# A fifth buffer for pieces of the adjacency matrix, with fewer buffers behind it, in a two-layer graph kernel

**Profile.** How to read it: one execution, slowest core, us unless ns; L and a number is a source line. 1 busy time by engine, 2 the same in 40 slices (tenths; PEclk the granted TensorE clock), 3 DMA queues, 4 the chain that set the end, 5 groups by cost and what they waited for, 6 DMA issues and landing times.

```text
span 635.1 us, 6940 instructions
## 1 busy us (share of the span) xinstructions
PE 613.9 (97%) x2296; PEld 414.2 (65%) x2296; DVE 540.0 (85%) x558; ACT 345.5 (54%) x456; POOL 544.7 (86%) x281
## 2 busy tenths in 40 slices
PE   8889999999999999899999999999999999999896
PEld 5356666566466566576667667667667677776464
DVE  4899788877878999889989988998998988987694
ACT  2492866694273355756555545546546546545352
POOL 2599799399589498999989989999998899988593
PEclk9989999999989999999999999999999999999999
DMA  9998989889999899999999999739999999999971
GB/s 326 383 360 321 336 317 340 298 298 297 353 342 370 277 346 335 347 348 347 344 347 345 335 348 334 221 66 231 334 348 343 346 332 331 340 335 309 293 201 33
DMA packets 151492, 197.73 MB, mean 311 GB/s; under 512 B 5280, under 2 KB 134560, under 8 KB 151456
## 3 DMA queue, kind: packets, MB, share of 16 engines
q1 hardware_dynamic: 86176, 132.92, 64.2%
q10 hardware_dynamic: 65280, 64.36, 33.8%
HBM read 195.17 MB, written 2.10 MB: 311 GB/s over the span
## 4 chain that ended last, share of the span: by engine, by line
PE 55%; POOL 18%; DMA 13%; issue 7%; DVE 2%; ACT 2%; SPq 2%; ACTq 1%; POOLq 0%; DVEq 0%
DMA raw<-in_adj_dram 13%; PE dg L441 12%; PE dg L458 10%; POOL a_lo L848 10%; PE dg L448 9%; PE dg L447 9%; PE m_ps L364 7%; POOL at_lo L202 6%; PE m_ps L384 2%; PE m_ps L369 2%; PE m_ps L370 2%; PE m_ps L471 2%; ACTq L280 1%; SPq L322 1%; DVE turned L738 1%
## 5 line engine op out<-in xcount | busy, mean ns | idle before, releaser
L202 POOL TENSOR_TENSOR at_lo<-turned,at_hi 128x1024 fp32r<-128x1024 f32 x152 | 359.4, 2409 | 38.4 <-ACT at_hi L578 38.2
L738 DVE STREAM_TRANSPOSE turned<-raw 128x1024 f32<-128x1024 f32 x216 | 256.3, 1219 | 29.8 <-DMA raw<-in_adj_dram 22.4
L578 ACT ACTIVATE at_hi<-turned 128x1024 fp32r<-128x1024 f32 x152 | 156.3, 1055 | 112.1 <-PE dg L448 49.3
L848 POOL TENSOR_TENSOR a_lo<-raw,a_hi 128x1024 fp32r<-128x1024 f32 x62 | 146.1, 2399 | 21.6 <-ACT a_hi L539 21.3
L693 DVE TENSOR_TENSOR dg<-raw,dg 128x2048 f32<-128x2048 f32 x60 | 137.5, 2291 | 28.6 <-DMA raw<-in_adj_dram 26.6
L447 PE MATMUL dg<-at_hi,f_hi 128*128 128x512 f32 x384 | 153.2, 399 | 4.8 <-ACT at_hi L578 4.8
L448 PE MATMUL dg<-at_hi,f_lo 128*128 128x512 f32 x384 | 151.4, 394 | 0.0
L458 PE MATMUL dg<-at_lo,f_hi 128*128 128x512 f32 x384 | 145.1, 459 | 2.1 <-DVE at_lo L202 1.2
L364 PE MATMUL m_ps<-raw,h 128*128 128x512 f32 x264 | 118.4, 594 | 3.1 <-DMA raw<-in_adj_dram 1.9
L441 PE MATMUL dg<-turned,f_w 128*128 128x512 f32 x256 | 120.2, 592 | 0.0
L458 PEld LDWEIGHTS dg<-at_lo,f_hi 128*128 128x128 f32 x384 | 71.8, 189 | 44.9 <-issue 28.7
(11 more groups left out here) (55 smaller groups left out, 339.0 us busy)
## 6 DMA issues: line engine op xcount, KB each, us to landing
raw<-in_adj_dram SPq DMA_DIRECT2D x64, 1024.0 KB, 7.2
raw<-in_adj_dram ACTq DMA_DIRECT2D x122, 512.0 KB, 13.6
raw<-in_adj_dram SPq DMA_DIRECT2D x118, 512.0 KB, 13.2
out_dram<-zs SPq DMA_DIRECT2D x12, 128.0 KB, 14.7
x_rows<-in_x_dram SPq DMA_DIRECT2D x2, 256.0 KB, 5.6
x_rows<-in_x_dram SPq DMA_DIRECT2D x1, 512.0 KB, 11.2
out_dram<-zs SPq DMA_DIRECT2D x4, 64.0 KB, 1.8
out_dram<-zs ACTq DMA_DIRECT2D x4, 64.0 KB, 2.0
```

Source lines behind the costliest of these rows:

```text
L202: return eng.tensor_tensor(at_lo[:, place(unit)], turned_tile(unit), at_hi[:, s % RING3].bitcast(f32), ALU.subtract)
L578: act.activation(at_hi[:, s % RING3], turned_tile(unit), ACT.Copy).then_inc(hi3_done, 1)
L738: dve.transpose(dst, src).then_inc(t3_done, 1)
L848: pool.tensor_tensor(a_lo[:, s % RING1], raw1[:, v % RAW1, i], a_hi[:, s % RING1].bitcast(f32), ALU.subtract).then_inc(lo1_done, 1)
```

**Timings so far.**

| | before |
|---|---|
| time, median of 3 runs | 635.71 us (634.63 to 637.06) |
| profiled execution | 636.93 us, span 635.1 us |
| busy, share of the span | PE 97%, POOL 86%, DVE 85%, PEld 65%, ACT 54% |
| DMA | 197.73 MB, mean 311 GB/s |
| chain that ended last | PE 55%, POOL 18%, DMA 13%, issue 7% |

**Computes.**

```python
h = jnp.maximum(_layernorm(x, axis=-1), 0.0)
x = x + (adj.T @ h) * inv_deg[:, None]      # inv_deg = 1 / adj.sum(axis=0), 0 where infinite
h = jnp.maximum(_layernorm(x, axis=-1), 0.0)
x1 = jax.nn.swish((adj @ h) @ W + b)
x2 = jax.nn.swish((adj @ x1) @ W + b)
return x + x2
```

**Patch.** The number of piece buffers in sweeps 2 and 3 (`RAW3`) goes from 4 to 5, and with it the number of pieces kept from sweep 2 into sweep 3. Room for it comes from `zs` and `nT`, which are single now, from `RING3` (4 to 3) and from `TURN` (9 to 8). The residual is added into `x` in place and stored from there, and the stores of the output rows, but for the last ones, come behind the last load on SyncE's queue. Around the end of sweep 2 the pieces of two groups alternate, and so do those at the start of sweep 3. `closing` says which matmul ends a group.

```diff
-RAW3 = 4
-TURN = 9
-TURN_OFF = 4
+RAW3 = 5
+TURN = 8
+TURN_OFF = 3
 REST_LAG = 2
-RING3 = 4
+RING3 = 3
 ORDER = (0, 1, 2, 3, 4, 5, 6, 7, 7, 6, 0, 1, 2, 3, 4, 5)
 FIRST = ((0, 0), (0, 1), (0, 2), (1, 0), (1, 1), (1, 2), (0, 3), (1, 3))
-PIECES = FIRST + tuple((n, q) for n in range(2, 2 * GROUPS) for q in range(QUARTERS))
+
+TAIL2 = ((6, 3), (7, 3), (6, 2), (7, 0), (6, 0), (7, 1), (6, 1), (7, 2))
+HEAD3 = tuple((n, q) for q in range(QUARTERS) for n in (GROUPS, GROUPS + 1))
+PIECES = (FIRST + tuple((n, q) for n in range(2, GROUPS - 2) for q in range(QUARTERS)) + TAIL2 + HEAD3
+          + tuple((n, q) for n in range(GROUPS + 2, 2 * GROUPS) for q in range(QUARTERS)))
...
 KEPT = range(SWEEP2, SWEEP2 + RAW3)
-STORES = {48 + 8 * r + b: (r, b) for r in (0, 1) for b in range(4)}
 SP_BLOCKS, ACT_BLOCKS = (0, 1), (2, 3)
+STORE_ORDER = (0, 2, 1, 3)
...
-        raw3 = {3: sb("raw3_3", [P, GB, BC], into=sweep2)}
-        nT = sb("nT", [P, 2, QC], into=sweep2)
-        zs = sb("zs", [P, 2, QT, P], into=sweep2)
+        raw3 = {n: sb(f"raw3_{n}", [P, GB, BC], into=sweep2) for n in (3, 4)}
+        zs = sb("zs", [P, QT, P], into=sweep2)
+        nT = sb("nT", [P, QC], into=sweep2)
...
+        def last_split(n):
+            return max(unit for unit in splits3 if PIECES[unit // QU][0] == n)
+
+        def closing(n):
+
+            if last_split(n) + REST_LAG >= last_unit(n):
+                return last_split(n), True
+            return last_unit(n), False
...
+            elif i == 4:
+
+                eng.wait_ge(main1_done, QUARTERS * PAIRS)
+                eng.wait_ge(deg_added, QUARTERS * PAIRS)
             elif i >= RAW3:
                 eng.wait_ge(t3_done, QU * (i - RAW3 + 1))
...
             for b in blocks:
-                eng.dma_start(out_nodes[q, b][:, m], zs[b * SB:(b + 1) * SB, r % 2, m]).then_inc(y_out[r % 2], 16)
+                eng.dma_start(out_nodes[q, b][:, m], x[b * SB:(b + 1) * SB, q * QT:(q + 1) * QT][:, m])\
+                   .then_inc(y_out, 16)
...
                 if i not in KEPT:
                     load3(sp, i, SP_BLOCKS)
-                if i in STORES:
-                    r, b = STORES[i]
-                    store(sp, GROUPS // 2 + r, 0, (b,))
-            store(sp, GROUPS - 2, 0, range(P // SB))
+            for r in range(QUARTERS, GROUPS - 1):
+                store(sp, r, 0, STORE_ORDER)
...
-            act.wait_ge(xw_done, r - 1) if r >= 2 else None
+            act.wait_ge(xw_done, r) if r >= 1 else None
...
                 if unit == 1:
                     load3(act, 3, ACT_BLOCKS)
+                    load3(act, 4, ACT_BLOCKS)
...
-                if 2 <= r < QUARTERS + 2:
-                    dve.wait_ge(x1_ready, r - 1)
-                elif r >= QUARTERS + 2:
-                    dve.wait_ge(y_out[r % 2], 16 * (P // SB))
+                if 1 <= r <= QUARTERS:
+                    dve.wait_ge(x1_ready, r)
+                elif r > QUARTERS:
+                    dve.wait_ge(silu_done, r)
...
-                dve.tensor_tensor(zs[:, r % 2, m], m_tiles(r, part), x[:, q * QT:(q + 1) * QT][:, m], ALU.add)\
+                rows = x[:, q * QT:(q + 1) * QT][:, m]
+                dve.tensor_tensor(rows, m_tiles(r, part), rows, ALU.add)\
                    .then_inc(y_ready, 1)
```

More of the change, by code:

```diff
@@ L110, in build @@
         f3_w = sb("f3_w", [P, UC * len(WHOLE3), P], into=sweep2)
-        raw3 = {3: sb("raw3_3", [P, GB, BC], into=sweep2)}
-        nT = sb("nT", [P, 2, QC], into=sweep2)
-        zs = sb("zs", [P, 2, QT, P], into=sweep2)
+        raw3 = {n: sb(f"raw3_{n}", [P, GB, BC], into=sweep2) for n in (3, 4)}
+        zs = sb("zs", [P, QT, P], into=sweep2)
+        nT = sb("nT", [P, QC], into=sweep2)
         w = sb("w", [P, P], into=sweep2)
         bias = sb("bias", [P, P], into=sweep2)
+        spare = sb("spare", [P, 256], into=sweep2)
         at_hi = sb("at_hi", [P, RING3, UC, GROUP], f32r, into=sweep2)
@@ L118, in build @@
             raw3[n] = sb(f"raw3_{n}", [P, GB, BC], into=sweep2)
-        spare = sb("spare", [P, 256], into=sweep2)
         turned = sb("turned", [P, TURN, UC, GROUP], into=whole_tiles)
@@ L163, in build @@
         y_ready = sem("y_ready")
-        y_out = [sem("y_out0"), sem("y_out1")]
+        y_out = sem("y_out")
         block = ctx.enter_context(nc.Block())
@@ L333, in _ @@
                     load3(sp, i, SP_BLOCKS)
-                if i in STORES:
-                    r, b = STORES[i]
-                    store(sp, GROUPS // 2 + r, 0, (b,))
-            store(sp, GROUPS - 2, 0, range(P // SB))
+            for r in range(QUARTERS, GROUPS - 1):
+                store(sp, r, 0, STORE_ORDER)
             for part in parts(GROUPS - 1):
                 store(sp, GROUPS - 1, part, SP_BLOCKS)
-            for r in (0, 1):
-                sp.wait_ge(y_out[r], 16 * (P // SB) * sum(len(parts(n)) for n in range(QUARTERS + r, GROUPS, 2)))
+            sp.wait_ge(y_out, 16 * (P // SB) * sum(len(parts(n)) for n in range(QUARTERS, GROUPS)))
         @block.tensor
@@ L441, in main3 @@
                         mm = pe.matmul(acc, f_w[:, UC * WHOLE3.index(j) + c], turned[:, place(unit), c],
-                                       start=first and c == 0, stop=False)
+                                       start=first and c == 0, stop=closing(n) == (unit, False) and c == UC - 1)
                 else:
@@ L458, in rest3 @@
                     mm = pe.matmul(dg[:, 0, (n % 2) * 512:(n % 2 + 1) * 512], f_hi[:, r + c], at_lo[:, place(unit), c],
-                                   start=False, stop=unit + 1 == last_unit(n) and c == UC - 1)
+                                   start=False, stop=closing(n) == (unit, True) and c == UC - 1)
                 mm.then_inc(rest3_done, 1)
@@ L470, in xw @@
                     for m in range(QT)[tiles(r, part)]:
-                        mm = pe.matmul(m_ps[:, m * P:(m + 1) * P], nT[:, r % 2, m * P:(m + 1) * P], w[:, :],
+                        mm = pe.matmul(m_ps[:, m * P:(m + 1) * P], nT[:, m * P:(m + 1) * P], w[:, :],
                                        start=True, stop=True)
@@ L582, in copy_n @@
                 act.wait_ge(main3_done, last_unit(n) + 1)
-                act.wait_ge(rest3_done, split3(last_unit(n) - 1) + 1)
-                act.wait_ge(xw_done, r - 1) if r >= 2 else None
+                act.wait_ge(rest3_done, split3(last_split(n)) + 1)
+                act.wait_ge(xw_done, r) if r >= 1 else None
                 half = ORDER[n] % 2
-                act.activation(turned_nodes(nT[:, r % 2], half),
+                act.activation(turned_nodes(nT[:, :], half),
                                natural(dg[:, 0, (n % 2) * 512:(n % 2 + 1) * 512]), ACT.Copy).then_inc(n_copied, 1)
             def silu(r, part=0):
-                z = zs[:, r % 2, tiles(r, part)]
+                z = zs[:, tiles(r, part)]
                 act.wait_ge(z_ready, r + part + 1)
@@ L601, in x1_hi @@
                     at = UC * (WHOLE3 if j in WHOLE3 else SPLIT3).index(j)
-                    ins = act.activation(dst[:, at:at + UC], zs[:, r % 2, tiles], ACT.Copy)
+                    ins = act.activation(dst[:, at:at + UC], zs[:, tiles], ACT.Copy)
                 ins.then_inc(x1_split, 1)
@@ L744, in add_bias @@
                     dve.wait_ge(b_loaded, 16)
-                if 2 <= r < QUARTERS + 2:
-                    dve.wait_ge(x1_ready, r - 1)
-                elif r >= QUARTERS + 2:
-                    dve.wait_ge(y_out[r % 2], 16 * (P // SB))
-                dve.tensor_tensor(zs[:, r % 2, m], m_tiles(r, part),
+                if 1 <= r <= QUARTERS:
+                    dve.wait_ge(x1_ready, r)
+                elif r > QUARTERS:
+                    dve.wait_ge(silu_done, r)
+                dve.tensor_tensor(zs[:, m], m_tiles(r, part),
                                   bias[:, :].rearrange("p (a d) -> p a d", a=1)
@@ L861, in lo_x1 @@
                     at = UC * SPLIT3.index(r * QU + mm)
-                    ins = pool.tensor_tensor(f3_lo[:, at:at + UC], zs[:, r % 2, UC * mm:UC * mm + UC],
+                    ins = pool.tensor_tensor(f3_lo[:, at:at + UC], zs[:, UC * mm:UC * mm + UC],
                                              f3_hi[:, at:at + UC].bitcast(f32), ALU.subtract)
```

**Predicted.** TensorE was taken to set the pace up to 570 us and DMA near the end; 635.7 - 4.5 (TensorE's idle time at the end) + 0.5 (ScalarE stalls) = 631.7 us, range 625.5 to 639.

**Outcome.** Change in run time: +0.53%.

The kernel after takes 638.25 us (636.52 to 639.64, 12 runs) against 635.19 us (632.71 to 637.46, 12 runs) before: ratio 1.0053, 95% interval 1.0034 to 1.0073. It is slower by 0.5%, where a gain of 4 us was forecast. The profiled execution took 639.64 us, its span is 637.8 us. It moved 195.63 MB, 2.1 MB less than before.

What follows compares the result with a forecast made beforehand.

Steps and rivals of the forecast that it cites:

- the loads set the end: From 580 to 620 us DMA sets the pace; TensorE loses 4.5 us there, which the change gives back.
- the loads land 6.3 us earlier by the fifth kept piece and about 3 us by the stores: In sweep 3, 2.1 MB less to load and two stores moved back land loads some 9 us earlier; beyond 4.5 is slack.
- ScalarE's stalls cost 0.5 us: In sweep 2, a fuller DMA queue and two more early issues hold ScalarE, adding 0.5 us.
- ahead by enough: After two issues of 5.62 us, ScalarE still waited 3.90 us for its place, so it was taken as sufficiently ahead.
- this way to the slower side: ScalarE, held at issues with one rounded place less, is late at some ten pieces: 10 us added, 641 us; slower 0.18.
- The fewer places: Three rounded places instead of four and eight unit places instead of nine let ScalarE run less far ahead of TensorE.

**Why the prediction was wrong.**

**That the loads set the end, and that the change takes this away: right, and the gain was larger than said.** The idle time of TensorE from 580 to 620 us was to give back 4.5 us. The stretch from the seventh product with `W` to the eighth fell from 51.29 to 44.46 us, by 6.83 us. The step was sized by TensorE's idle time as the busy columns show it, and the profile models the ends of matmuls; marks on the same work in both traces give the full size.

**That the loads land 6.3 us earlier by the fifth kept piece and about 3 us by the stores: the stores were priced too low, and the kept piece was not needed.** With nothing but the stores moved behind the last load (and the residual added in place for it), the kernel before took 629.46 us instead of 635.14 us, and its last stretch was 44.47 us, the same as with all of the change. The stores' 1 MB cost more than its bytes: from 580 to 600 us DMA moved 294 and 279 GB/s before, and 342 and 348 GB/s with the stores moved. The load that is saved added nothing to this that was measured. It was saved where DMA had time to spare: from 415 to 425 us, around the kept pieces, DMA moved 46 GB/s before and 2 GB/s after, while TensorE was busy for 10.00 of 10 us in both. What the fifth piece would bring with the stores still among the loads was not run, so its 6.3 us are neither shown nor refuted.

**That ScalarE's stalls cost 0.5 us: wrong, and this decided the sign.** The start of sweep 2 (from ScalarE's copy of the last message of sweep 1 to the first product with `W`) and the stretch from there to the seventh lost 5.62 and 3.93 us, 9.55 us together, and 6.7 us of it went when ScalarE's issues were put back. The main cause of the slower time is that ScalarE, which rounds for TensorE, now issues its half of the loads one piece earlier: at the start of sweep 2 four issues and then two more hold it until 235.45 us, its next rounding comes at 235.57 instead of 229.94 us, TensorE waits 4.39 us in all for it and for two later ones that this delays, and the start of sweep 2 takes 63.16 instead of 57.54 us. With these issues put back to their old units, and all else of the change kept, the kernel took 631.64 us instead of 638.25 us, and the start 57.72 us. With two more early issues given to ScalarE in the kernel before, it took 643.71 us, though DMA was slower in that run too.

The prediction had read, later in the trace, that two issues held ScalarE for 5.62 us from 317.84 us on, and that it still waited 3.90 us for its place afterwards, so that it was ahead by enough. That is a misreading. The idle time of 3.90 us ends at 323.58 us, where the rounding begins, and the second issue ends at 323.46 us: the wait lies inside the issues and not behind them. The place was free from 320.76 us on, by the semaphores in the trace, and the unit turned at 321.92 us; ScalarE rounded as soon as the issues let it go. They cost nothing there for another reason, which TensorE's busy time before shows in the second column:

```profile
315.00:320.00 5.00, 5.00 (x20) 3.41 (x19) 4.10 (x5) 2.95 (x3) 5.00 (x3) 1.00 1.10 347
320.00:325.00 5.00, 5.00 (x23) 4.02 (x22) 4.76 (x5) 1.42 (x2) 4.32 (x3) 1.00 1.10 349
```

TensorE still had work for all of that time. At the start of sweep 2 a hold of the same size reached it; that less had been rounded ahead there is the likely reason, and was not measured. A wait was priced from a misread row, in a stretch where it is hidden.

The prediction did name this way to the slower side, but as ten small delays that need the smaller number of places. Most of it is one delay at one spot, and the places don't matter for it: with three rounded and eight unit places alone, the start was 57.37 us.

The Trainium skill bears on it from two sides. "DMA: Bandwidth & Descriptors", section "Issuing engines are not separate DMA queues", says that issuing on several engines saves only the sequencer's time for the issue, which is usually small beside the DMA itself. Here it isn't always small: the two issues of 512 KB that came last in ScalarE's way took 2.76 and 2.91 us, against a median of 13.2 us from issue to landing, and that time is taken from rounding. Its section "Rules for kernel authors" advises to issue a DMA early and wait late, as the setup then overlaps; here the earlier issue cost 5.6 us, since the engine that issued had work that TensorE waited for.

**The fewer places: a smaller cost, of the right kind.** Three rounded and eight unit places, added to the kernel with the stores moved, cost 1.58 us between the first and the seventh product (295.43 against 293.85 us). Of the 3.93 us that this stretch lost in the kernel after, 1.24 us went with the issues when they were put back; some 1.1 us are left for the fifth buffer or the alternating pieces, and which of the two it is stays open.

So the change is a gain of 6.83 us from the stores, and 9.55 us of costs for a fifth buffer that, with the stores moved, paid for nothing that was measured.

**What to carry to other kernels.**

A load issued on an engine that also computes is paid from that engine's time: at the start of sweep 2 the first two issues held ScalarE for 0.86 us in the kernel before, and two issues behind four others for 5.70 us in the kernel after. Before prefetching deeper, look at how long each issue holds the engine at the stage's start, or try another engine for it, which was not done here. Read the idle time of a row together with the issues on the same engine's queue: it ends where the row begins, and the engine named as its cause need not be the one. Where loads set the end of a stage, first move stores out from between them: that cost no memory here and gave all of the gain. Compare two traces by marks on the same work, and split a bundled change: its best part alone was 8.8 us faster than the whole.

**What was not expected of the hardware.**

With stores of 128 KB among the loads DMA lost more than their bytes: the stretches from 580 to 600 us moved 294 and 279 GB/s, though DMA was busy all the time (share 1.11 and 1.12), and 342 and 348 GB/s with the stores moved. The stores count in these rates. The last store between the loads was issued at 573.97 us, and the low rate goes on behind it; the median store took 14.7 us from issue to landing. A low rate at a full share is not bound to stores: in the run with two more early issues on ScalarE, DMA moved 207 and 217 GB/s from 230 to 240 us at 1.13 and 1.12, with no store. What lowers it stays open.

In the run with two more early issues on ScalarE, TensorE was busy for 0.48 us from 235 to 240 us, and then worked at half the clock, 1.2 GHz, from 240 to 245 us. From its busy time by stretch:

```profile
235.00:240.00 5.00, 0.48 (x2) 0.34 (x2) 4.91 (x13) 1.45 (x2) 0.32 (x1) 0.87 1.12 217
240.00:245.00 5.00, 5.00 (x15) 3.93 (x15) 0.00 (x0) 1.61 (x2) 5.00 (x3) 0.50 1.10 348
```

Five microseconds at 0.50 are about 2.5 us of work at the full clock. By this estimate the clock could make up much of what that start lost beyond the kernel after's (8.2 against 5.6 us), but DMA was slow in the same stretch, and the two were not taken apart. In the kernel after, whose waits were at most 2.66 us each, the granted clock stayed at 1.00 from 225 to 255 us.
